# Two heads in each half of TensorE's rows: half-array score matmuls, split stack transfers and a third score pair in a two-layer perceiver kernel

### What is the reference?

```python
def cross(queries, ctx, Wq, bq, Wk, bk, Wv, bv, Wo, bo):  # 16 heads of 8
    q, k, v = queries @ Wq + bq, ctx @ Wk + bk, ctx @ Wv + bv   # by heads
    # layer 1 only: q and k are normalized within each head, with gamma and beta
    weights = softmax(einsum('bhld,bhsd->bhls', q, k) * 8 ** -0.5)
    return einsum('bhls,bhsd->bhld', weights, v).reshape(B, L, 128) @ Wo + bo
x = x + cross(layernorm(x), ctx, ...)   # L0, then self attention and experts
x = x + cross(layernorm(x), ctx, ...)   # L1, then self attention and experts
```

### What was edited?

The four heads of a group are laid out as two heads in rows 0 to 63 and two in rows 64 to 127 of `kst` and `qst`; a half holds 16 rows each of high, high (with the low part of the queries), the shift, and low. A score matmul of 256 columns over 98 rows becomes two of 128 columns, each over 64 rows, that write two different banks; a matmul for maxima takes 64 rows, not 96. `kst` is set to ones as a whole by GpSimd, since the shift's rows lie inside each half. Stack transfers go in pieces of 16 rows, one half of them issued from SyncE and the other from GpSimd. The query weights are spread to the new rows on the chip: by GpSimd in layer 0, by VectorE in layer 1. In the last group of a layer the scores take turns among three pairs of banks, the third one being banks of the maxima. The order of scores and maxima within a step changes slightly.

```diff
-QROWS = 3 * GC
-KROWS = QROWS + 2
+QROWS = P
+XR = 3 * GC
+HR = 64
+HC = GC // 2
+LO_Q, SHIFT, LO_K = HC, 2 * HC, 3 * HC
...
+LAST = (NG - 1) * NB
+def score_pair(b):
+
+    return 2 * (b % 2) if b < LAST else (2 * (LAST % 2), 4, 2 - 2 * (LAST % 2))[(b - LAST) % 3]
...
+            kind, _, m = SLOTS[upto - 1]
+            upto -= kind == "max" and m % 2 == 0
...
-        qst = sb("qst", [P, NG, GQ], F32R)
+        qst = sb("qst", [P, NG, P], F32R)
         vaug = sb("vaug", [P, NT, H, AUG])
-        prob = sb("prob", [P, PROBS, BT * GQ])
+        prob = sb("prob", [P, PROBS, 2, BT * P])
...
+        wq0s, wq1s = flat[:, 0:NG * P], w0[:, 0:NG * P]
...
+        def spread(copy, to, w, n, step=XR):
+
+            tv = to[:, 0:n * P].rearrange("k (g s j c) -> k g s j c", g=n, s=2, c=HC)
+            wv = w[:, 0:n * step].rearrange("k (g u c) -> k g u c", g=n, c=HC)
+            for p in range(2):
+                last = copy(tv[:, :, p], wv[:, :, p].unsqueeze(2).to_broadcast([P, n, HR // HC, HC]))
+            return last
+        def stack_half(queue, l, g, k, p):
+            G = NG * l + g
+            b0, b1 = KC[k]
+            a, b = b0 * CW, min(b1 * CW, S)
+            queue.wait_ge(k_split, l * NB + min(b1, NB))
+            queue.wait_ge(ones_set, G % 2 + 1)
+            if G >= 2:
+                queue.wait_ge(scores_done, NB * (G - 2) + b1)
+            for r, src in ((0, khi), (LO_Q, khi), (LO_K, klo)):
+                to = HR * p + r
+                queue.dma_start(kst[to:to + HC, G % 2, a:b].bitcast(F32),
+                                src[g * GC + HC * p:g * GC + HC * (p + 1), a:b]).then_inc(in_stack[G % 2][k][p], 16)
...
             def stack(l, g, k):
-                G = NG * l + g
-                b0, b1 = KC[k]
-                a, b = b0 * CW, min(b1 * CW, S)
-                sp.wait_ge(k_split, l * NB + min(b1, NB))
-                if G >= 2:
-                    sp.wait_ge(scores_done, NB * (G - 2) + b1)
-                for r, src in ((0, khi), (1, khi), (2, klo)):
-                    sp.dma_start(kst[r * GC:(r + 1) * GC, G % 2, a:b].bitcast(F32),
-                                 src[g * GC:(g + 1) * GC, a:b]).then_inc(in_stack[G % 2][k], 16)
+                stack_half(sp, l, g, k, 0)
...
+            def stack(l, g, k):
+                stack_half(pool, l, g, k, 1)
+            nc.gpsimd.memset(kst[:, 0, :].bitcast(F32), 1.0).then_inc(ones_set, 1)
+            pool.wait_ge(in_pack["const"], 16)
+            spread(nc.gpsimd.tensor_copy, rowsof, ident, 1).then_inc(ev("spread0"), 1)
+            pool.wait_ge(in_pack["early"], 16)
+            spread(nc.gpsimd.tensor_copy, wq0s, view["wq0x3"], NG).then_inc(ev("wq0_spread"), 1)
+            nc.gpsimd.memset(kst[:, 1, :].bitcast(F32), 1.0).then_inc(ones_set, 1)
+            pool.wait_ge(ones_set, 2)
             nc.gpsimd.memset(vaug[:, :, :, DH], 1.0).then_inc(v_ones, 1)
             pool.wait_ge(v_ones, 1)
+            ahead = 2
+            for k in range(len(KC) + ahead):
+                if k < len(KC):
+                    stack(0, 0, k)
+                if k >= ahead:
+                    stack(0, 1, k - ahead)
+            pool.wait_ge(in_pack["raw1"], 16)
             pool.wait_ge(q_ready, 1)
-            for s in range(2):
-                nc.gpsimd.memset(kst[QROWS:KROWS, s, :].bitcast(F32), 1.0).then_inc(ones_set, 1)
-                pool.wait_ge(ones_set, s + 1)
+            spread(nc.gpsimd.tensor_copy, rowsof, view["cen"], 1).then_inc(ev("spread1"), 1)
+            for g in (2, 3):
+                for k in range(len(KC)):
+                    stack(0, g, k)
...
+                for k, (_, b1) in enumerate(KC):
+                    if c == min(b1 + 2, NB - 1):
+                        stack(1, 0, k)
+            for g in range(1, NG):
+                for k in range(len(KC)):
+                    stack(1, g, k)
...
-                        w = tiles(i) * GQ
-                        b0 = 2 * (B % 2)
-                        nc.scalar.activation(prob[:, B % PROBS, 0:w],
-                                             ps[:, b0:b0 + 2, :].rearrange("p a b -> p (a b)")[:, 0:w],
+                        w = tiles(i) * P
+                        b0 = score_pair(g * NB + i)
+                        nc.scalar.activation(prob[:, B % PROBS, :, 0:w], ps[:, b0:b0 + 2, 0:w],
                                              ACT.Exp, scale=XSCALE).then_inc(exp_done, 1)
...
-            def stack_queries():
-                link(V.tensor_copy(q_b[0:QROWS, :].bitcast(F32R), q_a[0:QROWS, :]))
-                link(V.tensor_tensor(q_b[GC:2 * GC, :].bitcast(F32R), q_a[GC:2 * GC, :], q_b[GC:2 * GC, :], ALU.subtract))
-                qv = q_b[0:QROWS, :].rearrange("p (g q) -> p g q", g=NG)
-                for h in range(HG):
-                    last = V.tensor_scalar(qst[0:QROWS, :, h * T:(h + 1) * T], qv, view["hmask"][:, h:h + 1], None, ALU.mult)
+            def row_masks():
+
+                V.tensor_reduce(lowrow[:, 0:1], ident.rearrange("p (s r) -> p s r", s=2)[:, :, LO_Q:LO_Q + HC], AX2, ALU.add, negate=True)
+                heads = ident.rearrange("p (r h d) -> p r h d", h=2, d=DH)
+                for h in range(HG // 2):
+                    last = V.tensor_reduce(hmask[:, h:h + 1], heads[:, :, h, :], AX2, ALU.add)
+                link(last)
+                for p in range(2):
+                    V.memset(hmask[HR * p + SHIFT:HR * p + SHIFT + HC, :], 0.0)
+            def stack_queries(q):
+                link(V.tensor_copy(q_b.bitcast(F32R), q))
+                link(V.scalar_tensor_tensor(q_a, q_b, lowrow[:, 0:1], q, ALU.mult, ALU.add))
+                qv = q_a.rearrange("p (g q) -> p g q", g=NG)
+                for h in range(HG // 2):
+                    last = V.tensor_scalar(qst[:, :, h * T:(h + 1) * T], qv, hmask[:, h:h + 1], None, ALU.mult)
                 last.then_inc(q_ready, 1)
...
-                    V.tensor_copy(qst[QROWS:KROWS, g, :], ps[QROWS:KROWS, bnk, 0:GQ]).then_inc(shift_ready, 1)
+                    for p in range(2):
+                        r = HR * p + SHIFT
+                        last = V.tensor_copy(qst[r:r + 2, g, :], ps[r:r + 2, bnk, p * P:(p + 1) * P])
+                    last.then_inc(shift_ready, 1)
...
-                return one(ps[:, bnk, 0:width(k)], qst[0:QROWS, G % NG, p * P:(p + 1) * P], kst[0:QROWS, G % 2, a:b])
+                r = slice(HR * p, HR * (p + 1))
+                return one(ps[:, bnk, 0:width(k)], qst[r, G % NG, :], kst[r, G % 2, a:b])
...
-                if B % (NG * NB) >= 2:
-                    pe.wait_ge(exp_done, B - 1)
-                dst = ps[:, 2 * (B % 2):2 * (B % 2) + 2, :].rearrange("p a b -> p (a b)")
+                b = B % (NG * NB)
+                if b == LAST + 1:
+                    pe.wait_ge(max_read, (G // NG + 1) * READS_OF_LAYER)
+                elif b >= 2:
+                    pe.wait_ge(exp_done, B - 1 if b <= LAST else B - 2)
                 for t in range(tiles(i)):
                     a = (BT * i + t) * P
-                    last = one(dst[:, t * GQ:(t + 1) * GQ], kst[0:KROWS, G % 2, a:a + P], qst[0:KROWS, G % NG, :])
+                    for p in range(2):
+                        r = slice(HR * p, HR * (p + 1))
+                        last = one(ps[:, score_pair(b) + p, t * P:(t + 1) * P], kst[r, G % 2, a:a + P], qst[r, G % NG, :])
                 last.then_inc(scores_done, 1)
...
-                                   prob[:, B % PROBS, t * GQ + p * P:t * GQ + (p + 1) * P],
+                                   prob[:, B % PROBS, p, t * P:(t + 1) * P],
...
-                    for G, i in here[:-1]:
+                    for G, i in here:
                         scores(G, i)
-                        for s in left[:2]:
+                        upto = 2 if left and SLOTS[left[0]][0] == "max" else 3
+                        for s in left[:upto]:
                             max_slot(l, s)
-                        left = left[2:]
-                    scores(*here[-1])
-                    for s in left[:1]:
-                        max_slot(l, s)
+                        left = left[upto:]
                     for G, i in before:
                         weighted(G, i)
-                    for s in left[1:]:
+                    for s in left:
...
+            pe.wait_ge(ev("spread0"), 1)
+            one(ps[:, 6, 256:256 + NG * T], rowsof[0:XR, :], view["bq0x3"].unsqueeze(2).to_broadcast([XR, NG, T]), stop=False)
+            pe.wait_ge(ev("wq0_spread"), 1)
             for g in range(NG):
-                last = one(ps[0:QROWS, 6, 256 + g * T:256 + (g + 1) * T], view["wq0x3"][:, g * QROWS:(g + 1) * QROWS], yT[:, :])
+                last = one(ps[:, 6, 256 + g * T:256 + (g + 1) * T], wq0s[:, g * P:(g + 1) * P], yT[:, :], start=False, stop=(g == NG - 1))
             last.then_inc(ev("q0_ps"), 1)
...
```

More of the change, by code:

```diff
@@ L10 @@
 AX = mybir.AxisListType.X
+AX2 = mybir.AxisListType.XY
 P = 128
@@ L103 @@
 FIRST = [("wk0", P, D), ("bk0", P, 1)]
```

(63 more changed lines are left out.)

### What did one profiled run look like?

One profiled execution on the slowest core, in us unless ns is written; L12 is line 12 of the kernel. 1 busy time (PEld: TensorE's weight loads), 2 busy tenths in 40 slices (PEclk: granted clock), 3 DMA queues, 4 the chain that ended last, 5 costly groups with the idle time before them and its releaser, 6 DMA issues.

```text
span 337.3 us, 7441 instructions
## 1 busy us (share of the span) xinstructions
PE 303.1 (90%) x3154; PEld 223.4 (66%) x3154; DVE 218.7 (65%) x451; ACT 169.1 (50%) x224; POOL 29.6 (9%) x21
## 2 busy tenths in 40 slices
PE   4998989999999998988767897999999999988976
PEld 2566858778787764555256784877878777556755
DVE  2688788788883112773996798888888401647771
ACT  2553346566566657693954134665656685012000
POOL 2660000000000012331350000000000000000000
PEclk9998999999999999997989799999999999999979
DMA  7868945546200630201033999994589400000000
GB/s 256 277 141 194 208 115 119 122 108 131 54 2 2 239 164 2 48 22 28 0 82 67 207 282 431 284 209 96 116 238 432 184 2 3 0 2 1 2 0 6
DMA packets 8113, 41.11 MB, mean 122 GB/s; under 512 B 2192, under 2 KB 2512, under 8 KB 7568
## 3 DMA queue, kind: packets, MB, share of 16 engines
q1 hardware_dynamic: 7936, 40.32, 42.5%
q10 hardware_dynamic: 144, 0.31, 0.3%
HBM read 21.32 MB, written 0.03 MB: 63 GB/s over the span
## 4 chain that ended last, share of the span: by engine, by line
PE 71%; DVE 16%; ACT 7%; DMA 2%; issue 2%; SPq 0%; POOL 0%; ACTq 0%; DVEq 0%
PE ps L717 70%; ACT prob L349 2%; DVE mx L454 2%; DVE arena L476 2%; DVE arena L473 2%; DVE mx L448 2%; DMA kst<-arena 1%; DMA arena<-in_ctxT 1%; ACT arena L329 1%; ACT arena L331 1%; PE ps L868 0%; DVE arena L482 0%; DVE prob L525 0%; ACT arena L320 0%; DVE prob L597 0%
## 5 line engine op out<-in xcount | busy, mean ns | idle before, releaser
L349 ACT ACTIVATE prob<-ps 128x1024 f32<-128x1024 f32 (+1 forms) x104 | 101.1, 975 | 61.3 <-PE ps L717 60.1
L448 DVE TENSOR_REDUCE mx<-ps 128x1 f32<-128x512 f32 (+1 forms) x156 | 95.1, 654 | 22.5 <-PE ps L717 22.0
L717 PE MATMUL ps<-kst,qst 96*128 96x512 f32 (+1 forms) x208 | 78.1, 431 | 6.7 <-DVE qst L436 3.0
L717 PE MATMUL ps<-qst,kst 98*128 98x256 f32 x392 | 66.5, 291 | 2.9 <-DVE qst L443 2.1
L717 PEld LDWEIGHTS ps<-qst,kst 98*128 98x128 f32 x392 | 57.4, 189 | 12.7 <-ACT prob L349 2.9
L717 PE MATMUL ps<-prob,vaug 128*18 128x128 f32 x1568 | 57.4, 274 | 0.0
L717 PEld LDWEIGHTS ps<-kst,qst 96*128 96x128 f32 x208 | 35.9, 192 | 22.2 <-issue 9.0
L717 PEld LDWEIGHTS ps<-prob,vaug 128*18 128x18 f32 x1568 | 41.4, 97 | 10.2 <-ACT prob L349 6.1
L454 DVE TENSOR_REDUCE mx<-ps 128x2 f32<-128x1024 f32 (+1 forms) x26 | 29.1, 1157 | 4.5 <-PE ps L717 4.3
L314 ACT ACTIVATE vaug<-ps 128x512 f32<-128x512 f32 (+1 forms) x26 | 14.6, 571 | 27.3 <-PE ps L717 27.2
L467 DVE COPY avsb<-ps 128x256 f32<-128x256 f32 x8 | 3.4, 419 | 31.5 <-PE ps L717 31.5
(11 more groups left out here) (188 smaller groups left out, 274.4 us busy)
## 6 DMA issues: line engine op xcount, KB each, us to landing
kst<-arena SPq DMA_DIRECT2D x48, 192.0 KB, 3.3
kst<-arena SPq DMA_DIRECT2D x48, 128.0 KB, 2.5
arena<-in_experts SPq DMA_DIRECT2D x1, 5760.0 KB, 18.4
kst<-arena SPq DMA_DIRECT2D x24, 144.0 KB, 2.5
w<-in_experts SPq DMA_DIRECT2D x1, 3456.0 KB, 11.5
w<-in_late SPq DMA_DIRECT2D x1, 3284.5 KB, 11.3
arena<-in_experts SPq DMA_DIRECT2D x1, 3072.0 KB, 15.7
arena<-in_ctxT SPq DMA_DIRECT2D x2, 768.0 KB, 8.3
```

Source lines behind the costliest of these rows:

```text
L349: nc.scalar.activation(prob[:, B % PROBS, 0:w], ps[:, b0:b0 + 2, :].rearrange("p a b -> p (a b)")[:, 0:w], ACT.Exp, scale=XSCALE).then_inc ...
L448: V.reduce_max(mx[:, p, k:k + 1], ps[:, bnk, 0:width(k)], AX).then_inc(max_read, 1)
L717: return mm(out_, lhsT, rhs, start=start, stop=stop, skip_group_check=True)
```

### How fast was the old version?

| what | us |
|---|---|
| median of 3 runs (lowest to highest) | 339.89 (338.05 to 344.45) |
| the profiled execution, its time | 339.13 |
| its span in the trace | 337.3 |
| TensorE matmul busy | 303.1 (90%) |
| VectorE busy | 218.7 (65%) |
| ScalarE busy | 169.1 (50%) |
| GpSimd busy | 29.6 (9%) |

### What was predicted before the run?

TensorE paced the score groups, with VectorE to bound them after the change, and exponentials the last group. Gains of 13 and 5 us against about 3 us lost sum to 15 us: 325 us, 8 in 10 between 314 and 350.

### What happened to the run time?

Run time went up by 6.9%.

The change takes 365.94 us (median of 10 executions, 360.5 to 384.5) against 340.42 us (median of 10, 336.9 to 344.5): a ratio of 1.069, interval 1.062 to 1.076. The profiled execution of the change took 360.6 us.

A forecast was written before the change was run, and what follows sets the result against it.

The forecast's parts named there:

- about 3 us at the start: Kernel start: GpSimd clears whole stacks, spreads query weights and issues its half of the first stack late, costing about 3 us.
- TensorE falls below VectorE: Score groups: VectorE's own work sets the pace, 18.8 us instead of 21.03; 2.2 us off each of six groups, 13 us.
- Its premise: Score groups: if the halves run side by side, a matmul pair costs no more than 118 ns, two maxima about one.
- the 2.2: Score groups: predicted gain of 2.2 us in each of six groups.
- the 2.7 that I had estimated: Score groups: shift, copies and waits, estimated at about 2.7 us per group beside VectorE's 16.1 us of reductions.
- 5 us by a third score pair: Each layer's last group: ScalarE runs on, about 0.4 us off each of six steps in two layers, 5 us.
- The way to slower that I named: Score matmuls: the halves' weight loads run serially, a tile going from 118 to 222 ns, about 350 us; slower over 2%: 0.25.

### Why was the prediction wrong?

**The main cause.** The kernel got slower because each 32-row piece of a key stack is now moved as two transfers of 16 rows, and in the stretches where TensorE lives on these stacks the pieces come more slowly: 121 to 125 GB/s where 32-row pieces moved 202, with the DMA engines taken as fully. Put alone into the kernel before, the change's transfers cost as much as the whole change (362.4 against 338.5 us; the change took 365.9 against 340.4). With the halves all issued by SyncE, and GpSimd left as before, it was 356.5 against 340.6 us, with 143 to 154 GB/s. So the rows alone make more than half of that loss. The rest goes with what GpSimd took on: with whole pieces shared between both queues and GpSimd's clearing moved ahead, the kernel took 348.4 against 338.5 us though the pieces kept 198 to 201 GB/s; clearing and issuing were not separated. Fewer and larger 16-row transfers, 144 instead of 240, stayed at 118 to 123 GB/s. Put right inside the changed kernel, by interleaving the halves' rows so that one 32-row transfer by SyncE fills both, the loss fell by half, to 352.4 against 340.6 us.

Why 16-row pieces come more slowly is not shown. They are not slow by themselves: from 238 to 242 us of the change, while the engines stood, they moved 202 GB/s, and 220 in the same stretch with SyncE issuing all of them.

The Trainium skill, page "SBUF — State Buffer", section "Door 1: The DMA port swizzle (why `[64,N]` ≈ `[32,N]`)", says that the bandwidth of a transfer depends on how many of 16 memory ports its partitions reach, and lists 4 for 16 neighbouring partitions and 8 for 32. The trace agrees in direction while stacks are filled, 98 to 168 against 202 GB/s in windows of 4 us, and does not where 16-row pieces moved 202. Pieces that go from 32 neighbouring rows to every fourth of 128, which by that page's table reach all 16 ports on one side only, moved 180 to 206 GB/s: no more than 32 neighbouring rows.

**The second cause.** The half-array matmuls cost more, through the clock. With 32-row transfers in place, full-row matmuls instead of half-array ones brought the kernel from 352.4 to 342.9 us, within 0.8% of before. At full clock the step takes about the same in both, 3.15 and 3.18 us. In both the granted clock fell to 0.50 (the 1.2 GHz level) as layer 1's first group opened, after waits: TensorE had been busy for 2.60 of 5.00 us in the one and 2.36 of 4.00 in the other. With full-row matmuls it was back after 3 us and stayed at 1.00 through the next groups. With half-array matmuls it stayed at 0.50 from 211 to 221 us, though TensorE was busy in all of that stretch, and fell again in each of the next two groups; a step at 0.50 took 5.00 us. Which property of half-array work matters, the matmuls themselves or the waits between them, was not isolated. The two causes do not add up: in the change TensorE also waits for stacks in the very stretches where its clock is low.

**The term for the transfers, "about 3 us at the start" for late issue: this is the step that failed.** I priced when the transfers are issued, and not how fast a 16-row one moves. The first stack did go out 2.6 us later (14.80 against 12.16 us), but the first score group began 8.1 us later and took 3.5 us longer. With half-array matmuls and 32-row pieces it began only 1.6 us later than before, so the 3 us were enough for what they named; the transfers' own time was put at nothing. And the price came a second time, in layer 1, which the prediction left out: its stacks were late too, so SyncE reached the 9.2 MB of expert weights right before the third stack, whose first pieces landed only after 21 to 24 us, and layer 1's first group took 30.9 us instead of 20.0. I counted TensorE, VectorE and ScalarE as the only limits of the groups; but while the first stacks were filled the DMA engines were already taken in full (1.00 of their time from 36 to 40 us), so a lower rate had to show at once.

**"TensorE falls below VectorE, a group goes from 21.0 to 18.8 us, 13 us in all": wrong.** Its premise held: two half-array maxima take 0.50 us, the time of one (before 0.73 for two), and a pair of half score matmuls 122 ns against 118, nearly the same. But the change also reorders a step. It puts two maxima between the second scores and the value matmuls, and the second of those waits 0.26 us until VectorE has read its bank; VectorE then idles 0.67 us for the next maxima. So a step at full clock took 3.15 us, against 3.10 before. With the old order and the change's matmuls it took 2.76 us: a gain was there, and the new order spent it. I had taken the matmuls' times and left out the order in which they wait. But the gain was smaller than forecast: with the old order, at full clock, layer 0's second and third groups took 20.3 us each against 21.0, so 0.7 us of the 2.2. VectorE's reductions still waited 2.8 us for TensorE in such a group, so it did not go to VectorE's own work: shift, copies and waits came to 4.5 us beside 15.8 us of reductions, not to the 2.7 that I had estimated. Even the old order did not make the kernel faster in all (366.1 us), because late stacks and the low clock took it back in layer 1.

The Trainium skill, page "TensorEngine Tiling (Array Packing)", section "Key Properties", says that different tiles can load weights and multiply in parallel. The trace agrees: 0.50 us for two maxima, that of one. It also says that changing the tiling mode drains the engine; at each change between scores and value matmuls TensorE's weight loads show 0.21 to 0.24 us of idle time, though the kernel before shows 0.21 to 0.25 us there with other shapes, so that no run here prices the drain by itself.

**The last group of a layer, 5 us by a third score pair: right.** It is 2.4 us shorter in layer 0 and 2.2 in layer 1, 4.6 us in all; two blocks take 2.04 us, the time of their two exponentials, instead of 2.51. Part of it is the half-array matmuls' and not the third pair's: with the third pair and full-row matmuls, two blocks took 2.14 us, and the group was 1.8 us shorter in layer 0 and 1.5 in layer 1.

**The way to slower that I named, weight loads of the two halves one after the other, 350 us: did not occur.** A pair takes 122 ns, not 222. The kernel was slower for reasons that the prediction did not contain.

### What carries over to other kernels?

Before cutting transfers by rows, read in a window with the DMA engines at full share how many GB/s the present ones move, and price the stretches that live on them at a lower rate; a layout that keeps 32 rows in a transfer (here, interleaving the halves) avoided that loss. A transfer that becomes slower costs most where another large load stands in the same queue: follow the queue's order through every layer. Price a faster matmul by the step it stands in, with the waits of its new order, and look at the granted clock of the new shape before counting on its pace.

### What did the runs show of the hardware that I had not expected?

- While stacks are filled, SBUF-to-SBUF pieces of 16 rows moved 98 to 168 GB/s in windows of 4 us with the DMA engines at 0.91 to 1.08 of their time, those of 32 neighbouring rows 198 to 203 at 0.92 to 1.00. For 32 rows it made little difference which of the two queues issued them: a 192 KB piece landed in 3.4 us from GpSimd and 3.0 from SyncE. Pieces of 16 rows moved 202 GB/s at 1.04 in another stretch, so the number of rows alone does not set the rate.
- Once TensorE's granted clock had fallen to 0.50 after waits, it stayed there for 10 us under half-array matmuls though the engine was busy in 9.80 of 9.80 us; with full-row matmuls of the same work it was back after 3 us.
- VectorE slows down while GpSimd clears a tile. These are two clearings of the change and the two writes of the query stack beside them (start, length):

```profile
7.05 5.32 POOL L322 MEMSET kst<- 128x6272 f32 x1
...
11.31 2.80 DVE L494 TENSOR_SCALAR qst<-prob,hmask 128x256 fp32r<-128x256 f32 x2
...
12.43 1.54 POOL L324 MEMSET vaug<- 128x784 f32 x1
```

Before, with GpSimd idle, four such writes of 96 rows:

```profile
10.14 1.14 DVE L436 TENSOR_SCALAR qst<-prob,consts 96x256 fp32r<-96x256 f32 x4
```

That is 1.40 us each against 0.29. A cast of one shape, 96x256, took 2.54 us beside GpSimd's clearing, with that clearing moved ahead in the kernel before, and 0.29 us without.
